# A graph layer on one core: relation weights split later, counting work in smaller pieces, all message copies on ScalarE

**Profiler page.** The page is one execution under the profiler, slowest core; times in us unless marked ns, Lnnn a source line. Parts: engine busy times, 40 slices in busy tenths (PEclk is TensorE's granted clock), DMA queues, the critical chain, the costliest instruction groups (busy, mean ns, idle before and its releaser), DMA issues.

```text
span 721.8 us, 16666 instructions
## 1 busy us (share of the span) xinstructions
PE 669.0 (93%) x5255; PEld 642.0 (89%) x5255; DVE 654.3 (91%) x1398; ACT 603.8 (84%) x1279; POOL 463.6 (64%) x523
## 2 busy tenths in 40 slices
PE   4689999799998989998999999999999999999990
PEld 3579999799998989997999999999999999999990
DVE  6999999899999999879999999999999889999980
ACT  4566689799998889998888889888888889999980
POOL 2669927746777777406777777777777777752221
PEclk9999999999999999999999999999999999999996
DMA  6644559878888788958877787778776679998741
GB/s 214 264 164 155 176 175 298 308 246 269 277 272 279 252 274 229 332 194 294 267 247 233 241 239 248 244 235 253 245 234 241 238 240 361 359 356 297 255 172 51
DMA packets 68617, 179.16 MB, mean 248 GB/s; under 512 B 10461, under 2 KB 27256, under 8 KB 68534
## 3 DMA queue, kind: packets, MB, share of 16 engines
q1 hardware_dynamic: 48582, 125.53, 50.3%
q0 software_dynamic: 19536, 51.79, 23.5%
q10 hardware_dynamic: 416, 0.79, 0.3%
HBM read 101.08 MB, written 78.56 MB: 249 GB/s over the span
## 4 chain that ended last, share of the span: by engine, by line
PE 70%; DVE 22%; issue 3%; ACT 2%; DMA 1%; POOL 0%; SPq 0%; POOLq 0%; DVEq 0%; ACTq 0%
PE psO L1084 39%; PE psT L1041 14%; PE psO L1067 7%; DVE raw L655 6%; PE psO L1097 6%; DVE xr L897 4%; DVE tiles L746 3%; DVE hT_b L887 3%; PE psO L1073 3%; DMA xr<-in_x_dram 1%; ACT h L560 1%; DVE back L808 1%; DVE rank L805 1%; PE psR L1030 1%; ACT hT_a L568 1%
## 5 line engine op out<-in xcount | busy, mean ns | idle before, releaser
L560 ACT ACTIVATE h<-xr,nmean,rstd 128x256 f32<-128x256 f32 x392 | 212.4, 591 | 33.1 <-DVE nmean L665 32.4
L887 DVE TENSOR_TENSOR hT_b<-psT,hT_a 128x512 fp32r<-128x512 f32 x282 | 192.1, 681 | 24.6 <-ACT hT_a L568 23.4
L1041 PE MATMUL psT<-ident,h 128*128 128x128 f32 x1200 | 182.1, 275 | 12.9 <-ACT h L560 12.8
L568 ACT ACTIVATE hT_a<-psT 128x512 fp32r<-128x512 f32 x282 | 165.8, 588 | 21.3 <-PE psT L1041 18.3
L1084 PE MATMUL psO<-wr_a,hT_a 128*128 128x256 f32 x912 | 174.2, 313 | 0.0
L1041 PEld LDWEIGHTS psT<-ident,h 128*128 128x128 f32 x1200 | 143.6, 142 | 25.1 <-issue 10.2
L1084 PE MATMUL psO<-wr_a,hT_b 128*128 128x256 f32 x912 | 148.5, 285 | 15.2 <-DVE hT_b L887 15.0
L475 POOL DMA_INDIRECT gs<-in_x_dram,gidx x108 | 108.7, 1006 | 57.5 <-issue 31.4
L1084 PE MATMUL psO<-wr_b,hT_a 128*128 128x256 f32 x912 | 145.6, 282 | 0.0
L532 POOL DMA_INDIRECT out_dram<-orow,oidx x99 | 97.6, 986 | 74.0 <-SPq L408 40.2
L1084 PEld LDWEIGHTS psO<-wr_a,hT_b 128*128 128x128 f32 x912 | 124.8, 191 | 18.7 <-DVE hT_b L887 18.4
(11 more groups left out here) (177 smaller groups left out, 784.6 us busy)
## 6 DMA issues: line engine op xcount, KB each, us to landing
out_dram<-xr SPq DMA_DIRECT2D x98, 512.0 KB, 3.5
xr<-in_x_dram SPq DMA_DIRECT2D x97, 512.0 KB, 5.9
msgs<-gs SPq DMA_DIRECT2D x18, 768.0 KB, 4.5
smat<-dsts SPq DMA_DIRECT2D x25, 256.0 KB, 5.8
gs<-in_L_gnn_W_dram SPq DMA_DIRECT2D x2, 1024.0 KB, 11.3
gs<-in_x_dram,gidx POOLq DMA_INDIRECT x108
orow<-in_x_dram,gidx POOLq DMA_INDIRECT x100, 4.1
gs<-msgs,midx POOLq DMA_INDIRECT x100, 5.0
```

Of the source, the lines that this page charges most:

```text
L560: ins = A.activation(h[j.n % 2][:, c, :], rows1, ACT.Relu, scale=rstd[u][:, t:t + 1], bias=nmean[u][:, t:t + 1])
L568: A.activation(into[j.n % 2][:, :, :], psT[j.n % 2][:, :, :], ACT.Copy).then_inc(hT_ready, 1)
L887: V.tensor_tensor(hT_b[j.n % 2][:, :, :], psT[j.n % 2][:, :, :], hT_a[j.n % 2][:, :, :].bitcast(F32), ALU.subtract).then_inc(hb_ready, 1)
L1041: ins = nc.tensor.transpose(psT[j.n % 2][:, t * KC + k, :], h[j.n % 2][:, t, k * P:(k + 1) * P], ident[:, :])
```

**Starting point.**

- profiled execution: 723.6 us, span 721.8 us
- TensorE matmul busy: 669.0 us (93%)
- VectorE busy: 654.3 us (91%)
- ScalarE busy: 603.8 us (84%)
- GpSimd busy: 463.6 us (64%)
- VectorE busy, 0 to 40 us: 32.28 us, TensorE 22.74 us
- VectorE busy, 55 to 130 us: 73.05 us, TensorE 72.36 us
- TensorE waiting for a split in MSG (145 to 325 us): 8.2 us in 7 waits

**Reference program.**

```python
h = jnp.maximum(_layernorm(x, axis=-1), 0.0)
seg = dst * 8 + edge_type
sums = segment_sum(h[src], seg, num_segments=n * 8)
cnt = segment_sum(ones, seg, num_segments=n * 8)
mean = (sums / jnp.maximum(cnt, 1.0)[:, None]).reshape(n, 8, 256)
out = jnp.einsum('nri,rio->no', mean, W) + h @ W_root + bias
x = x + relu(out)
```

**Patch.** The relation weights are rounded in eight parts, one in each of the first eight SORT steps, where ScalarE rounded four parts in step 1. GpSimd subtracts the parts behind its last lane, where it did so before its first. Two node tiles and the bias rows are loaded ahead of the weights. In MSG all three edge pairs are copied out of PSUM by ScalarE (two before, and one by VectorE), and no dense job is seeded (one per step before), so both take the bias from a matmul. The counting tasks are cut into halves and placed behind the fourth and the fifth job of a step; statistics of the step after next move to the first three jobs.

```diff
-COPIED = (0, 1)
-WPARTS = 4
-SEEDED = {PRE: (), SORT: (0, 1), LINK: (0, 1), MSG: (1,), BRIDGE: (0, 1), AGG: (0, 1), ROOT: (1,)}
+COPIED = (0, 1, 2)
+WPARTS = 8
+SEEDED = {PRE: (), SORT: (0, 1), LINK: (0, 1), MSG: (), BRIDGE: (0, 1), AGG: (0, 1), ROOT: (1,)}
...
-            for s in range(2, 4):
+            for s in range(2, 5):
                 load_x(s)
             for t in range(2):
                 sp.dma_start(bias_two[:, t, :], b1.broadcast_to([P, F])).then_inc(s_btwo, 16)
+            load_x(5)
             for k in range(KC):
                 sp.dma_start(w_sb[:, k * R * F:(k + 1) * R * F].rearrange("p (r o) -> p r o", r=R),
...
-            for c in range(WPARTS):
-                pool.wait_ge(s_rounded, c + 1)
-                G.tensor_tensor(w_b[:, part(c)], w_sb[:, part(c)], w_a[:, part(c)].bitcast(F32),
-                                ALU.subtract).then_inc(s_halved, 1)
             pool.wait_ge(s_cols, 1)
             for b in range(BLOCKS):
                 if not lanes_on_dve(b // BATCH):
...
+            for c in range(WPARTS):
+                pool.wait_ge(s_rounded, c + 1)
+                G.tensor_tensor(w_b[:, part(c)], w_sb[:, part(c)], w_a[:, part(c)].bitcast(F32),
+                                ALU.subtract).then_inc(s_halved, 1)
...
-                    if st.s == 1:
-                        for c in (2 * i, 2 * i + 1):
-                            round_weights(c)
...
+                if st.kind == SORT and st.nth < WPARTS:
+                    round_weights(st.nth)
...
-            def forward_runs():
-                link(V.tensor_tensor_scan(rank[:, 0:FLAT], notfirst[:, 0:FLAT], onehot[:, 0:FLAT], 0.0, ALU.mult, ALU.add))
+            def forward_runs(half):
+                c = slice(half * FLAT // 2, (half + 1) * FLAT // 2)
+                link(V.tensor_tensor_scan(rank[:, c], notfirst[:, c], onehot[:, c], 0.0, ALU.mult, ALU.add))
...
-            msg_tasks = {0: take_destinations, 1: destination_rows, 2: destination_columns, 3: same_rows,
-                         4: forward_runs, 5: backward_runs, 6: run_ends, 7: join_blocks, 8: forward_joined,
-                         9: backward_joined, 10: own_counts, 11: weights, 12: take_weights, 13: steps_needed}
+            msg_tasks = {(0, 4): take_destinations, (1, 4): destination_rows, (2, 4): destination_columns,
+                         (3, 4): same_rows, (4, 3): forward_low, (4, 4): forward_high,
+                         (5, 3): backward_high, (5, 4): backward_low, (6, 3): clear_carries, (6, 4): run_ends,
+                         (7, 3): take_ends, (7, 4): join_blocks, (8, 1): carry_counts,
+                         (8, 4): forward_joined, (9, 3): forward_high, (9, 4): take_carried,
+                         (10, 3): backward_high, (10, 4): backward_low, (11, 3): both_ways, (11, 4): own_counts,
+                         (12, 3): first_counts, (12, 4): last_counts, (13, 1): weights, (13, 4): take_weights,
+                         (14, 3): steps_needed, (14, 4): steps_stored}
...
-                            many = 2 if i == (0 if st.kind == AGG else 3) else 1
+                            many = 2 if i == 0 or i == 2 else 1
                             bn(far, [q for _, q in zip(range(many), pieces)])
...
-                        if last and st.kind == MSG and st.nth in msg_tasks:
-                            msg_tasks[st.nth]()
+                        if st.kind == MSG and (st.nth, i) in msg_tasks:
+                            msg_tasks[st.nth, i]()
```

More of the change, by code:

```diff
@@ L352, in edges_done @@
         def edges_done(eng, st):
-            if st.kind == MSG:
-                eng.wait_ge(fin_c, max(j.c for j in st.jobs if j.copied) + 1)
-            eng.wait_ge(fin_e, max(j.e for j in st.jobs if not j.dense and not j.copied) + 1)
+            wait(eng, fin_c, max([j.c + 1 for j in st.jobs if j.copied], default=0))
+            wait(eng, fin_e, max([j.e + 1 for j in st.jobs if not j.dense and not j.copied], default=0))
         def part(c):
@@ L397, in _ @@
                              W[:, k * P:(k + 1) * P, :].rearrange("r p o -> p r o")).then_inc(s_w, 16)
-            for s in range(4, XRING):
+            for s in range(6, XRING):
                 load_x(s)
@@ L802, in same_rows, with forward_low, forward_high, backward_high @@
                 link(V.memset(by_type(notfirst)[:, :, 1:2], 1.0))
-            def forward_runs():
-                link(V.tensor_tensor_scan(rank[:, 0:FLAT], notfirst[:, 0:FLAT], onehot[:, 0:FLAT], 0.0, ALU.mult, ALU.add))
-            def backward_runs():
-                link(V.tensor_tensor_scan(back[:, ::-1], notfirst[:, FLAT + 1:0:-1], onehot[:, ::-1], 0.0,
-                                          ALU.mult, ALU.add))
+            def forward_runs(half):
+                c = slice(half * FLAT // 2, (half + 1) * FLAT // 2)
+                link(V.tensor_tensor_scan(rank[:, c], notfirst[:, c], onehot[:, c], 0.0, ALU.mult, ALU.add))
+            def forward_low():
+                forward_runs(0)
+            def forward_high():
+                forward_runs(1)
+            def backward_high():
+                link(V.tensor_tensor_scan(back[:, FLAT:FLAT // 2:-1], notfirst[:, FLAT + 1:FLAT // 2 + 1:-1],
+                                          onehot[:, FLAT:FLAT // 2:-1], 0.0, ALU.mult, ALU.add))
+            def backward_low():
+                link(V.tensor_tensor_scan(back[:, FLAT // 2::-1], notfirst[:, FLAT // 2 + 1:0:-1],
+                                          onehot[:, FLAT // 2::-1], 0.0, ALU.mult, ALU.add))
             def run_ends():
@@ L816, in run_ends, with clear_carries, take_ends, join_blocks @@
                                       rowd[:, P - 1:P].broadcast_to([BLOCKS, R]), ALU.is_equal))
-            def join_blocks():
+            def clear_carries():
+                link(V.memset(carry_row[:, :, :], 0.0))
+            def take_ends():
                 from_pe()
                 link(V.tensor_copy(link_row[:, :, :].rearrange("r c b -> r (c b)"), psP[0:R, 0:4 * BLOCKS]))
-                link(V.memset(carry_row[:, :, :], 0.0))
+            def join_blocks():
                 tl, hd, jn, wh = (link_row[:, c, :] for c in range(4))
-                fa, fc, ga, gc, cf, cb = (carry_row[:, c, :] for c in range(6))
+                fa, fc, ga, gc = (carry_row[:, c, :] for c in range(4))
                 B = BLOCKS
@@ L828, in join_blocks, with carry_counts @@
                 link(V.tensor_tensor(gc[:, 0:B - 1], jn[:, 1:B], hd[:, 1:B], ALU.mult))
+            def carry_counts():
+                fa, fc, ga, gc, cf, cb = (carry_row[:, c, :] for c in range(6))
                 link(V.tensor_tensor_scan(cf, fa, fc, 0.0, ALU.mult, ALU.add))
@@ L835, in forward_joined, with take_carried @@
                 link(V.tensor_copy(by_type(onehot)[:, :, 0], psR[0:BLOCKS, 0:R]))
-                forward_runs()
-            def backward_joined():
+                forward_low()
+            def take_carried():
                 link(V.memset(by_type(notfirst)[:, :, 0:2], 0.0))
@@ L843, in backward_joined, with both_ways, counts_of, first_counts @@
                 link(V.tensor_copy(onehot[:, P:FLAT + 1:P], psR[0:BLOCKS, R:2 * R]))
-                backward_runs()
+            def both_ways():
+                link(V.tensor_tensor(rank[:, 0:FLAT], rank[:, 0:FLAT], back[:, 0:FLAT], ALU.add))
             def own_counts():
-                link(V.tensor_tensor(rank[:, 0:FLAT], rank[:, 0:FLAT], back[:, 0:FLAT], ALU.add))
                 link(V.tensor_tensor(rank[:, 0:FLAT], rank[:, 0:FLAT], onehot[:, 0:FLAT], ALU.mult))
+            def counts_of(half):
+                c = slice(half * P // 2, (half + 1) * P // 2)
+                link(V.tensor_reduce(roww[:, c], by_type(rank)[:, :, c].rearrange("b r j -> b j r"), AX_X, ALU.add))
+            def first_counts():
+                counts_of(0)
+            def last_counts():
+                counts_of(1)
             def weights():
-                link(V.tensor_reduce(roww[:, :], by_type(rank).rearrange("b r j -> b j r"), AX_X, ALU.add))
                 link(V.tensor_scalar(roww[:, :], roww[:, :], -1.0, 1.0, ALU.add, ALU.max))
@@ L864, in steps_needed, with steps_stored @@
                 link(V.tensor_scalar(need_i[:, 1, :], need_i[:, 0, :], 9, None, ALU.arith_shift_right))
+            def steps_stored():
                 link(V.tensor_scalar(need[:, 0, :], need[:, 0, :], float(LASTROW), None, ALU.is_ge))
@@ L1130, in _ @@
                             turn_carries()
-                        if st.nth == 12:
+                        if st.nth == 13:
                             turn_weights()
```

**Estimate beforehand.** VectorE was taken to bound the opening, and TensorE the message stage unless VectorE is late. About 4 us saved in the opening and 3.5 to 4 in messages, together 8: 724 - 8 = 716 us, between 710 and 722.

**Effect.** About level: a run takes 0.35% more time than it did.

The changed kernel takes 726.61 us (median; 725.2 to 727.51), the kernel before 724.41 us measured beside it: a ratio of 1.0035, with a 95% interval of 1.0021 to 1.0049. It is slower by about 2.2 us. The profiled execution took 725.2 us, its span is 723.4 us.

The account below looks back on a forecast made before the run.

Parts of the forecast that it names:

- The opening's gain: In the opening, moving GpSimd's subtraction away from VectorE's products and small operations takes 5 to 6 us off the path.
- ScalarE's 4 us of rounding: In the opening, the rounding that leaves ScalarE's second step was claimed to be hidden under VectorE's work.
- the price of the collision in the new place: Behind GpSimd's last lane, the subtraction collides with VectorE's sorting work: 2 us charged, leaving about 4 us net saved.
- GpSimd idled 14 us there: Behind the last lane GpSimd idled 14.12 us before its first gather, so the subtraction was claimed to fit.
- the prediction's own way to the other side: Sorting stalls 6 us on the subtraction, pieces delay splits, bias matmuls cost 7 us: about 728 us; chance of slower 0.07.
- the counting pieces: In the message stage, counting costs about 10 us; microsecond pieces, with VectorE's copy gone, should hide 8 us.
- The second bias matmul: In the message stage, TensorE's extra bias write costs 0.38 us, partly overlapped, say 0.25 per step: 4.5 us over 18 steps.
- The whole stage: Message stage: hidden counting work less the bias matmuls, net 3.5 to 4 us saved.

**Why the prediction was wrong, and where it was right.**

**The forecast was 716 us, faster by 8 us; the kernel takes 726.61 us against 724.41 us. The main cause is GpSimd's subtraction for the relation weights in its new place, beside VectorE's 0/1 columns.** In that place SORT steps 7 to 9 take 9.75, 9.13 and 7.91 us, before the change 5.90, 5.75 and 5.51 us: 9.6 us more. With the subtraction left out (ScalarE copying the weights in its place) and all else kept, they take 5.89, 5.75 and 5.52 us and the kernel 717.37 us. With rounding and subtraction put back to their old place the steps are as short, and the kernel takes 722.53 us.

**The opening's gain was right: 5 to 6 us forecast, 5.9 us measured.** VectorE's two 100x1024 products fell from 3.23 and 3.27 us to 1.22 and 1.23 us, and a 1.97 us operation on 128x4 elements to 0.16 us: 5.9 us in all. At the end of PRE the changed kernel is 6.42 us ahead, but 0.53 us of that stood already at the end of PRE step 0, ahead of all of this (that end lies between 18.83 and 20.21 us in the seven profiles). ScalarE's 4 us of rounding, which left the step too, shows no gain of its own, as forecast. The lead stands unchanged up to SORT step 6 (6.27 us).

**The term that failed is the price of the collision in the new place: I charged 2 us, a figure worked out from no row, and it measured 9.6 us.** That GpSimd idled 14 us there was true and said only that the work fits on GpSimd. In the old place the subtraction met two products and one small operation of VectorE; in the new one it meets ten 0/1 columns, which took 4.25 + 4.70 us instead of 1.45 + 1.31 us, 6.2 us more, and a 0.16 us operation that took 1.05 us. That is 7.1 us; the prediction's own way to the other side named 6 us. Most of the rest is TensorE's clock: it waited 4.20 us for VectorE's split, its granted clock stood at 0.50 (1.2 GHz) from 100 to 106 us, and SORT step 9 cost 2.4 us more with the subtraction already done. A profile with the same subtraction bears this out: in the kernel that turned the edge weights one message step later and gathered one block less per step, TensorE waited 4.19 us for the same split, but its granted clock was 0.91 already from 104 to 106 us, and step 9 took 6.57 us instead of 7.91.

What tells the operations apart is in the rows: while the subtraction (two inputs in SBUF) ran, VectorE's columns grew (the longest 1.324 us, the median 0.332 us) and so did its operations with two SBUF inputs, while one that reads an input from PSUM kept its time (0.68 us), as did a reciprocal of one SBUF tile (0.17 us). The Trainium skill's page "SBUF — State Buffer", section "SBUF: two separate sides", says that GpSimd and VectorE share one pair of ports under an exclusive lock, held for a whole instruction, for which GpSimd's operations compete with VectorE's in a two-port mode, or with two SBUF inputs if the GpSimd operation reads SBUF. The trace agrees for the subtraction: a column's longest 1.324 us is about one subtraction (9.87 / 8 = 1.23 us) long. It shows no such lock for the lanes, GpSimd operations with one input: beside them five columns took 1.45 us, beside an idle GpSimd 1.31 us. The lanes are also smaller and another operation than the subtraction, and no run here shows which of these differences counts.

**In the message stage the counting pieces did what was forecast, as far as step 12: 8 us forecast, 7.2 us measured net of the bias matmuls, in steps 5 to 12.** Those eight steps took 87.4 us before and 80.1 us after, and TensorE's waits for a split in that stage, 8.2 us in 7 waits before, were gone. The second bias matmul was charged 0.25 us a step; over steps 1 to 4, which hold little counting work, the four steps took 39.27 us instead of 38.61 us, 0.17 us a step with all that changed in them. The whole stage took 181.5 us instead of 183.0 us: 1.5 us saved, where 3.5 to 4 us were forecast.

**The step that was missing is what shorter steps run into: 5.9 us came back in steps 13 to 17.** GpSimd gathers eight blocks a step there, and the last gather for message step 8 began at 192.82 us, for step 15 at 269.10 us: 10.9 us a step. Before the change it was 10.7 us, and steps 5 to 12 ran at 87.4 / 8 = 10.9 us, so the gathers kept up unseen; the changed kernel at 10.0 us used up their lead, and VectorE waited 1.95 us for rows in step 13. The change had also put the reciprocal right behind that wait and TensorE's turn of the edge weights one job behind the reciprocal, so that TensorE (3.67 us), VectorE and ScalarE (4.42 us) stood. With the turn one step later the kernel took 724.43 us, with step 13 at 10.99 us but step 15 at 13.15 us; with one block less gathered per step as well, 720.88 us, and step 15 at 9.73 us: the gathers' pace is shown as the cause of that wait. The share of the turn is less sure. With the turn left in step 13 and the weights' part undone, the gathers stood 1.2 us better against the steps, VectorE waited for no rows in step 13, and the step took 11.31 us. Without the subtraction the later turn gave 3.1 us (717.37 and 714.29 us). The gather for a later step waits for the store of an earlier one's messages, which is what GpSimd waits for when it has time left (21.3 us in 11 waits with the lighter gathers).

A part of the gathers' pace is VectorE again. The gather beside a 2.29 us scan took 2.80 us before the change, and 1.68 and 1.55 us beside its halves, against 0.95 us for most. The Trainium skill, the same page and section, says that VectorE in a two-port mode keeps GpSimd from writing the descriptors of the transfers that it issues. The scan is of another kind, with two SBUF inputs; the rows show that the gather is longer beside it too, and beside products of two SBUF tensors (1.74 and 1.55 us). No run here shows the descriptors themselves.

**What remains unsettled** is small: the runs don't tell how much of MSG step 0, which takes 8.0 to 9.6 us in the six profiles of the changed message stage, belongs to the change.

**What to carry to other kernels.**

Idle time of GpSimd is not free room: before work with two SBUF inputs goes there, look at what VectorE does in that stretch, and price each operation there that has two SBUF inputs, or has been seen to grow, at up to the length of one GpSimd instruction (here 1.23 us; five columns went from 1.45 to 4.25 us). When a stage is made shorter, compare its new step with the per-step work of the engines that only had to keep up (here 10.9 us of gathers against a new step of 10.0 us). And give a hand-over between engines a whole step, not one job: here one late transfer ahead of it stopped three engines.

**What was unexpected of the hardware.**

A stall of 4.20 us on TensorE cost more than itself: the granted clock was 0.50 from 100 to 106 us, and SORT step 9 was 2.4 us longer; in another profile the same stall was followed by a clock of 0.91 from 104 to 106 us, and the step was 1.1 us longer. Behind the 3.67 us stall in MSG step 13 the clock fell too, to 0.53 between 279 and 281 us. GpSimd operations with one SBUF input (the lanes, 0.60 us each, back to back) let VectorE's columns through almost at full speed, 1.45 against 1.31 us for five, and the subtraction, with two, about tripled them. And VectorE's scans and products of two SBUF tensors lengthened GpSimd's gathers, from 0.95 to between 1.55 and 2.80 us.
